# A transformer block with modulated layer norms on one core: the loads and the modulation at its start are staged anew, and the written-out order is set again

## Chip, core and metric

One core of a Trainium2 chip. The metric is the device time of one execution in microseconds. The kernel before took 1821.68 us, the median of three runs (1820.12 to 1823.28).

## What is computed

The input x is 4 batch elements of 1024 tokens with 256 features, all in float32. The reference, cut to what matters:

```python
mod = (silu(c) @ wmod).reshape(4, 6, 1, 256)
sa, ca, ga, sb, cb, gb = (mod[:, i] for i in range(6))      # one row per batch element
ga, gb = sign(ga) * max(|ga|, 0.25), sign(gb) * max(|gb|, 0.25)
h = layernorm(x) * (1 + ca) + sa
q, k, v = h @ Wq, h @ Wk, h @ Wv                             # 16 heads of 64
out = softmax(causal(q k^T / 8)) v
x = x + ga * (out @ proj_w.T + proj_b)
h = layernorm(x) * (1 + cb) + sb
g, u = fp4(h) @ fp4(w_gate).T, fp4(h) @ fp4(w_up).T          # 704 hidden features
x = x + gb * (fp4(silu(g) * u) @ fp4(w_down).T)
```

fp4 quantizes and dequantizes blocks of 16 values. The reshape of q, k and v mixes heads and tokens: 128 rows of x give everything that one "pair" of the kernel needs, two groups (g = 0, 1) of a causal attention of 1024 positions. There are 32 pairs, 8 for each batch element.

## The kernel before, in words

**Stages.** Each engine runs `step` for pair -1, 0, 1, ... 33 (function `run`). In the step of pair p TensorE does the scores and values of pair p, the query, key and value projections and the first maxima of pair p+1, the transposition of h of pair p+2, and what comes behind attention (output projection, feed-forward) of pairs p-1 and p-2. A step has 160 ticks. Five tables (`PE_AT`, `ACT_AT`, `DVE_AT`, `POOL_AT`, `SP_AT`) say at which tick of its step each engine does each piece; a tick above 160 belongs to the next step. The tables set only the order of the instructions on each engine. What waits for what is written with semaphores, and an engine that waits holds up all that stands behind it. The stage that is called the first stage below is the step of pair -1 (it projects pair 0), the second stage is the step of pair 0.

**Products in two parts.** A float32 product is made of three fast ones: each matrix is split into a high part (ScalarE's copy, `split_hi`, L636; `evac_hT`, L646; `evac_qk`, L660) and a low one (VectorE's subtraction, `split_lo`, L826; `lo_hT`, L850; `lo_qk`, L858). The products are at L1058, L1060 and L1062 (`three`). A projection unit (`project`, six of them: two of q, two of k, two of v) makes 512 columns; then ScalarE copies them (L674), TensorE transposes them (`trans_qk`, L1087), ScalarE and VectorE split them, and only then the next unit may overwrite the bank `pS`.

**Maxima.** For each of the 8 query tiles of a group TensorE makes the scores (`max_scores`, L1110) and VectorE their row maxima (`maxima`, L868). TensorE transposes the eight columns (`trans_max`, L1117), ScalarE negates them (`evac_m`, L681) and a DMA puts them beside q (L478). The scores proper (`scores`, L1131 and L1133) then have them subtracted, ScalarE takes the exponential (L689), GpSimd masks, TensorE multiplies with v (`values`, L1153).

**Prologue.** SyncE's queue issues every load. It loads c, both halves of `wmod` (L382) and the bias row, all on the semaphore `in_mod`; then x of pair 0 and six chunks of 0.5 MB with the query, key and value weights (`load_weights`, L412), each as two halves of 64 partitions, into three staging places (`PLACE`: two in `area`, one in `rows2`), where a place is loaded again once its chunk has been split. TensorE makes all 1536 columns of the modulation (L1022), VectorE turns them into six rows per batch element (`modulation_rows`, L799 to L809), and the queue writes them 8 times over to DRAM (`mod_scr`, L558), from where each pair reads its two rows (L429) and its four rows (L439) spread over 128 partitions. GpSimd multiplies and adds the first two (L591, L593), TensorE transposes h (`trans_h`, L1051). The remaining chunks are loaded, quantized (`quantize_weights`, ten operations of VectorE, L772 to L785), transposed (`trans_weights`, L1038) and split in the first two stages, at the ticks of "prepare" and "quant_w". They are PW (two chunks of the output projection), GU (three of gate and up) and WD (two of down). TensorE waits ahead of its first transposition until all six chunks of q, k and v are split.

## Time and profile before

| | |
|---|---|
| median of three runs | 1821.68 us |
| the profiled execution | 1820.79 us |
| its span | 1819.1 us |
| TensorE products busy | 1703.8 us, 94% of the span |
| TensorE weight loads busy | 1529.0 us, 84% |
| VectorE busy | 1383.6 us, 76% |
| ScalarE busy | 727.8 us, 40% |
| GpSimd busy | 218.2 us, 12% |
| DMA | 149.01 MB, mean 82 GB/s |
| first projection of pair 0 starts | 43.39 us |
| maxima of pair 0 (end of the first stage) transposed | 100.65 us |
| maxima of pair 1 (end of the second stage) transposed | 160.35 us |

The span is the time from the first to the last instruction of the profiled execution. Busy shares are means over stages with different limits, so the rows further down show single stages and places.

### The profile page before, as it was taken

To read this page: it belongs to the slowest core of one execution; us is meant where nothing else is said; L and a number is where in the kernel's file an instruction comes from. 1 tells how busy PE (TensorE), PEld (TensorE's weight loads), DVE (VectorE), ACT (ScalarE), POOL (GpSimd) and SP (SyncE) were. 2 spreads that over 40 slices of the span, in tenths; PEclk is the share of its full clock that TensorE was granted. 3 is DMA by queue.
4 is the path that set the end of the run, shared out by engine and by line. 5 is a ranking of instruction groups with operands and counts; after the bars stand their busy time and mean duration, and the time that the engine had idled before them with its cause. 6 is when DMAs were issued, how large, how long until landed. Compare 5 with 4: busy or idle time off the path is not lost.

```text
span 1819.1 us, 31921 instructions
## 1 busy us (share of the span) xinstructions
PE 1703.8 (94%) x11390; PEld 1529.0 (84%) x11390; DVE 1383.6 (76%) x3383; ACT 727.8 (40%) x1430; POOL 218.2 (12%) x521
## 2 busy tenths in 40 slices
PE   2479999999999999999999999999999999999984
PEld 1368888988989989888889898889898888898983
DVE  4666878778777787787878877878787778788764
ACT  2233444444444444443444444444444444444420
POOL 1001111111111111101111111011111110111000
PEclk7678999999999999999999999999999999999996
DMA  7113332333333323333323233233222332332210
GB/s 151 52 46 98 84 77 72 91 86 87 85 97 77 78 76 91 85 85 88 97 74 79 79 91 85 83 91 96 73 77 82 91 85 79 94 95 72 68 51 31
DMA packets 196310, 149.01 MB, mean 82 GB/s; under 512 B 154360, under 2 KB 168696, under 8 KB 194104
## 3 DMA queue, kind: packets, MB, share of 16 engines
q1 hardware_dynamic: 196152, 146.98, 31.1%
q8 instruction: 90, 1.47, 0.3%
q14 instruction: 68, 0.56, 0.1%
HBM read 75.17 MB, written 37.95 MB: 62 GB/s over the span
## 4 chain that ended last, share of the span: by engine, by line
PE 88%; DVE 6%; DMA 3%; issue 2%; SPq 1%; ACT 1%; POOL 0%; DVEq 0%; POOLq 0%; ACTq 0%
PE po L1153 23%; PE mx L1110 9%; PE sT L1131 8%; PE sT L1133 8%; PE pF L1058 6%; PE pS L1058 6%; PE pS L1060 5%; PE pF L1060 5%; PE pF L1062 5%; PE pS L1062 5%; PE pS L1087 3%; DVE mx L868 2%; PE pF L1173 1%; DMA area<-v_scr 1%; PE mx L1117 1%
## 5 line engine op out<-in xcount | busy, mean ns | idle before, releaser
L1153 PEld LDWEIGHTS po<-area 128*128 128x128 f32 x4608 | 696.4, 192 | 41.1 <-DMA area<-v_scr 3.8
L1153 PE MATMUL po<-area 128*128 128x65 f32 x4608 | 664.2, 259 | 3.1 <-DMA area<-v_scr 2.6
L689 ACT ACTIVATE area<-sT 128x512 f32<-128x512 f32 (+1 forms) x640 | 344.1, 555 | 404.4 <-PE sT L1133 402.8
L868 DVE CUSTOM_DVE_ANT_0 mx<-mx,mask_b 128x128 f32<-128x128 f32 (+7 forms) x512 | 389.7, 767 | 139.2 <-PE mx L1110 132.2
L1131 PE MATMUL sT<-q_st,k_st 128*128 128x512 f32 (+3 forms) x768 | 293.3, 388 | 2.0 <-DMA q_mx<-m_rows 1.8
L1133 PE MATMUL sT<-q_mx,k_one 65*128 65x512 f32 (+3 forms) x768 | 282.6, 376 | 0.0
L1110 PE MATMUL mx<-k_st,q_st 128*128 128x512 f32 (+3 forms) x768 | 272.7, 388 | 9.6 <-DVE m_col L868 9.1
L602 POOL TENSOR_SCALAR_AFFINE_SELECT area<-area 128x128 f32<-128x128 f32 (+1 forms) x384 | 133.5, 352 | 939.4 <-ACT area L689 939.2
L674 ACT COPY tok<-pS 128x512 f32<-128x512 f32 x192 | 112.2, 585 | 224.5 <-PE pS L1062 224.5
L1058 PE MATMUL pS<-w_hi,h_hi 128*128 128x512 f32 x384 | 172.1, 448 | 9.8 <-DVE q_st L858 5.5
L1110 PEld LDWEIGHTS mx<-k_st,q_st 128*128 128x128 f32 x768 | 144.2, 192 | 32.0 <-DVE m_col L868 17.0
L1060 PE MATMUL pS<-w_lo,h_hi 128*128 128x512 f32 x384 | 162.9, 424 | 0.0
L1062 PE MATMUL pS<-w_hi,h_lo 128*128 128x512 f32 x384 | 160.4, 418 | 0.0
L1131 PEld LDWEIGHTS sT<-q_st,k_st 128*128 128x128 f32 x768 | 146.9, 191 | 12.8 <-DMA q_mx<-m_rows 2.2
L1133 PEld LDWEIGHTS sT<-q_mx,k_one 65*128 65x128 f32 x768 | 147.5, 192 | 3.0
L858 DVE TENSOR_TENSOR k_one<-pS,k_st 64x512 fp32r<-64x512 f32 x128 | 88.1, 688 | 14.6 <-ACT k_st L660 10.5
L858 DVE TENSOR_TENSOR q_st<-pS,q_st 64x512 fp32r<-64x512 f32 x128 | 88.3, 690 | 7.5 <-ACT q_st L660 3.7
L1087 PE MATMUL pS<-ident,tok 128*128 128x128 f32 x512 | 91.1, 281 | 2.7 <-ACT tok L674 2.7
L660 ACT CAST q_st<-pS 64x512 fp32r<-64x512 f32 x128 | 78.2, 611 | 32.6 <-PE pS L1087 31.1
L1058 PEld LDWEIGHTS pS<-w_hi,h_hi 128*128 128x128 f32 x384 | 75.3, 196 | 17.6 <-DVE q_st L858 6.3
L660 ACT CAST k_st<-pS 64x512 fp32r<-64x512 f32 x128 | 77.7, 607 | 27.4 <-PE pS L1087 25.8
L1062 PEld LDWEIGHTS pS<-w_hi,h_lo 128*128 128x128 f32 x384 | 74.8, 195 | 13.8
(136 smaller groups left out, 2587.3 us busy)
## 6 DMA issues: line engine op xcount, KB each, us to landing
k_st<-k_st SPq DMA_DIRECT2D x32, 512.0 KB, 4.2
q_mx<-q_st SPq DMA_DIRECT2D x64, 256.0 KB, 4.8
v_scr<-tok SPq DMA_DIRECT2D x64, 256.0 KB, 2.1
area<-v_scr SPq DMA_DIRECT2D x64, 256.0 KB, 3.5
o_scr<-o_pos SPq DMA_DIRECT2D x128, 128.0 KB, 2.1
area<-o_scr SPq DMA_DIRECT2D x32, 512.0 KB, 3.2
rows<-mod_scr SPq DMA_DIRECT2D x32, 512.0 KB, 4.0
rows<-mod_scr SPq DMA_DIRECT2D x32, 256.0 KB, 4.3
```

What stands on the lines that cost most here:

```text
L660: a.copy(head_rows(dst[0:D, p.par, :], u, b), head_cols(b)).then_inc(qkhi_ok, 1)
L689: a.activation(probs[:, k % SLOTS, 0:UCOLS[u]], sT[:, k % 2, 0:UCOLS[u]], ACT.Exp, scale=SCALE).then_inc(exp_ok, 1)
L858: v.tensor_tensor(head_rows(lo, u, b), head_cols(b), head_rows(hi, u, b).bitcast(F32), ALU.subtract).then_inc(qklo_ok, 1)
L868: v.tensor_tensor_reduce(src, src, mask_b[:, (NT - 1 - t) * P:], 1.0, -3e38, ALU.add, ALU.max, accum_out=m_col[:, g, t:t + 1]).then_inc(mx ...
L1058: mm(dst, stat[0], mov[0], start=first, stop=False)
L1060: mm(dst, stat[0], mov[1], start=False, stop=False)
L1062: return mm(dst, stat[1], mov[0], start=False, stop=final)
L1087: last = tr(pS[:, j * P:(j + 1) * P], tok[:, j * P:(j + 1) * P], ident[:, :])
L1110: last = mm(mx[:, c0 + a:c0 + b], q, k_st[:, p.par, HD * g + a:HD * g + b], start=True, stop=True)
L1131: mm(sT[:, k % 2, o:o + n], k_st[:, p.par, ks], q_st[:, p.par, qs], start=True, stop=False)
L1133: last = mm(sT[:, k % 2, o:o + n], k_one[:, p.par, ks], q_mx[:, g, q0:q0 + n], start=False, stop=True)
L1153: last = mm(po[:, t % 4, :], probs[:, k % SLOTS, o + P * i:o + P * (i + 1)], v_pos[:, p.par, g, kt, :], start=(u in (0, 3) and i == 0), st ...
```

## The change

The columns of `wmod` are loaded in two parts: the 512 columns of the first two rows ahead of everything but c, the other 1024 after the query weights. The modulation is made in two parts as well (`modulation_rows1`, `modulation_rows2`), the second between the transposition of h and the first projection. Each part's rows go to DRAM once per batch element (`row1_scr`, `row2_scr`), and `rows1` and `rows2` are loaded with them only at each eighth pair. Weight chunks come in whole transfers of 128 partitions. Only the two query chunks are split in the prologue; key and value chunks are loaded after the first rows and split in the first stage, and a projection waits for its own chunks only. All tables have new numbers.

```diff
-    "m0": [138], "tok": [6, 12, 25, 62, 89, 120], "qk": [9, 19, 36, 66], "h": [146], "oT": [15, 24],
+    "m0": [141], "tok": [13, 21, 37, 57, 80, 86], "qk": [17, 31, 41, 62], "h": [122], "oT": [24, 32],
...
-    "prepare": [9, 52, 60, 61, 139, 219, 302],
+    "prepare": [10, 24, 25, 57, 145, 169, 228],
...
-        FIRST = 3 * EC
+        FIRST = EC
...
             for k in range(EC):
                 sp.dma_start(cT[:, 0, k, :], c[:, k * P:(k + 1) * P].rearrange("b p -> p b"),
-                             allow_slow_non_contiguous=True).then_inc(in_mod, 16)
-                sp.dma_start(area[:, 2048 + 6 * E * k:2048 + 6 * E * (k + 1)],
-                             wmod[k * P:(k + 1) * P, :]).then_inc(in_mod, 16)
-            sp.dma_start(pb_row[:, :], proj_b.partition_broadcast(P)).then_inc(in_mod, 16)
+                             allow_slow_non_contiguous=True).then_inc(in_mod[0], 16)
+            w_mod = area[:, 2048:2048 + 6 * E * EC].rearrange("p (k n) -> p k n", k=EC)
+            sp.dma_start(w_mod[:, :, 0:2 * E], wmod[:, 0:2 * E].rearrange("(k p) n -> p k n", p=P)).then_inc(in_mod[0], 16)
...
-                for r in range(i, i + m):
...
-                    for k in range(2):
-                        sp.dma_start(dst[cuts[k]:cuts[k + 1]], srcs[k]).then_inc(in_w[n % 4], 16)
+                for lo, hi, c0, c1, src in pieces(n):
...
+                    sp.dma_start(dst, src).then_inc(in_w[n % 4], 16)
...
             def load_rows1(p):
...
+                sp.wait_ge(row1_out, 16)
...
                 sp.dma_start(rows1[:, :, :].rearrange("p r e -> p (r e)"),
-                             mod_scr[p.index(), 0:2 * E].partition_broadcast(P)).then_inc(r1_in, 16)
+                             row1_scr[p.index() // PER_B].partition_broadcast(P)).then_inc(r1_in, 16)
...
+                if p.index() % PER_B == 0:
+                    sp.wait_ge(row2_out, 16)
+
+                    sp.wait_ge(prep_lo, split_count(len(CH)))
+                    sp.dma_start(rows2[:, :, :].rearrange("p r e -> p (r e)"),
+                                 row2_scr[p.index() // PER_B].partition_broadcast(P)).then_inc(r2_in, 16)
...
             for n in range(FIRST):
                 load_weights(n)
-                if n == 5:
-
-                    sp.wait_ge(prep_dve, MOD_STEPS)
-                    for rows, to in zip(mod_rows, (slice(0, 4 * E), slice(4 * E, 6 * E))):
-                        sp.dma_start(mod_scr.rearrange("(b r) n -> b r n", b=B)[:, :, to],
-                                     rows.unsqueeze(1).to_broadcast([B, PAIRS // B, rows.shape[1]])
-                                     ).then_inc(rows_out, 16)
-
-            sp.wait_ge(rows_out, 32)
+
+            sp.wait_ge(prep_dve, MOD_A)
+            sp.dma_start(row1_scr, mod_row1).then_inc(row1_out, 16)
+            sp.dma_start(w_mod[:, :, 2 * E:6 * E], wmod[:, 2 * E:6 * E].rearrange("(k p) n -> p k n", p=P)).then_inc(in_mod[1], 16)
             load_rows1(Pair(0, 0))
+            for n in range(FIRST, 3 * EC):
+                load_weights(n)
+            sp.dma_start(pb_row[:, :], proj_b.partition_broadcast(P)).then_inc(in_pb, 16)
+            sp.wait_ge(prep_dve, MOD_STEPS)
+            sp.dma_start(row2_scr, mod_row2).then_inc(row2_out, 16)
...
-            act.wait_ge(in_mod, 80)
+            act.wait_ge(in_mod[0], 48)
...
-            split_lo(0)
-            split_lo(1)
-            modulation_rows(prep_chain)
+            modulation_rows1(prep_chain)
...
-            split_lo(2)
-            split_lo(3)
             statistics1(Pair(0, 0))
-            split_lo(4)
+            split_lo(0)
             normalize1(Pair(0, 0))
-            split_lo(5)
+            split_lo(1)
+            modulation_rows2(prep_chain)
             lo_hT(Pair(0, 0))
...
-            pe.wait_ge(prep_lo, split_count(FIRST))
-            pe.wait_ge(ones_ok, 2)
-
...
+                if p.index() == 0 and u % 2 == 0:
+                    pe.wait_ge(prep_lo, split_count(EC * (u // 2 + 1)))
...
             for _ in trans_h(Pair(0, 0)):
                 pass
+            pe.wait_ge(in_mod[1], 16)
+            modulation(512, sT[0:B, 1, :])
+            modulation(1024, mx[0:B, 0:512]).then_inc(prep_pe, 1)
             run(step, pe)
```

How the order moves, at three places. First TensorE at its start, before (`sT<-area,cT` and `mx<-area,cT` are the modulation, `pS<-ident,xs` the transposition of h, `pF<-ident,area` the transposition of an output-projection chunk, `pS<-w_hi,h_hi` the first product of a projection):

```order
L1022 MATMUL sT<-area,cT 4x512 x4
L1022 MATMUL mx<-area,cT 4x512 x2
L1051 MATMUL pS<-ident,xs 128x128
L1053 MATMUL pS<-ident,xs 128x128
L1038 MATMUL pF<-ident,area 128x128 x8
L1058 MATMUL pS<-w_hi,h_hi 128x512
```

And after the change:

```order
L1046 MATMUL sT<-area,cT 4x512 x2
L1076 MATMUL pS<-ident,xs 128x128
L1078 MATMUL pS<-ident,xs 128x128
L1046 MATMUL sT<-area,cT 4x512 x2
L1046 MATMUL mx<-area,cT 4x512 x2
L1083 MATMUL pS<-w_hi,h_hi 128x512
```

The last four of the six modulation products now stand behind the transposition of h, and the transposition of weights stands no longer ahead of the first projection.

Second, VectorE from the low part of h on (`w_lo` and `pw_lo` are splits of weight chunks, `q_st<-pS,q_st` the split of a query unit, `k_one<-pS,k_st` that of a key unit, `amax<-area` the first operation that quantizes a gate chunk), before:

```order
L850 TENSOR_TENSOR h_lo<-pS,h_hi 128x256
L826 TENSOR_TENSOR pw_lo<-pF,pw_hi 128x4x128 x4
L858 TENSOR_TENSOR q_st<-pS,q_st 64x128x4 x2
L772 TENSOR_REDUCE amax<-area 128x64
L774 TENSOR_SCALAR qsc<-amax 128x64
L776 TENSOR_SCALAR qrs<-qsc 128x64
L777 RECIPROCAL qrs<-qrs 128x64
L778 TENSOR_TENSOR area<-area,qrs 128x1024
```

And after the change:

```order
L875 TENSOR_TENSOR h_lo<-pS,h_hi 128x256
L853 TENSOR_TENSOR w_lo<-rows,w_hi 128x1024
L853 TENSOR_TENSOR w_lo<-area,w_hi 128x1024 x2
L883 TENSOR_TENSOR q_st<-pS,q_st 64x128x4 x2
L853 TENSOR_TENSOR w_lo<-rows,w_hi 128x1024
L883 TENSOR_TENSOR q_st<-pS,q_st 64x128x4 x2
L853 TENSOR_TENSOR pw_lo<-pF,pw_hi 128x4x128 x2
L883 TENSOR_TENSOR k_one<-pS,k_st 64x128x4 x2
L853 TENSOR_TENSOR pw_lo<-pF,pw_hi 128x4x128 x2
L883 TENSOR_TENSOR k_one<-pS,k_st 64x128x4 x2
L792 TENSOR_REDUCE amax<-area 128x64
```

The quantization of the first gate chunk (`amax<-area`) moves from behind the first query unit to behind the second key unit, and the splits of key and value chunks come in between.

Third, TensorE in a later step, from the last maxima of a pair (the rows `mx<-k_st,q_st 128x512`) to their transposition (`mx<-ident,m_col`), before; `po<-area` are products with v and `pF<-ident,hq` the transposition of the hidden layer:

```order
L1110 MATMUL mx<-k_st,q_st 128x512
L1153 MATMUL po<-area 128x65
L1110 MATMUL mx<-k_st,q_st 128x512
L1153 MATMUL po<-area 128x65
L1051 MATMUL pS<-ident,xs 128x128
L1153 MATMUL po<-area 128x65
L1053 MATMUL pS<-ident,xs 128x128
L1153 MATMUL po<-area 128x65
L1227 MATMUL pF<-ident,hq 128x128 x3
L1117 MATMUL mx<-ident,m_col 8x128
L1153 MATMUL po<-area 128x65 x8
```

And after the change, from the row that follows the two products of the last maxima and the first matrix of the transposition of h and one product with v, to the transposition of the maxima:

```order
L1078 MATMUL pS<-ident,xs 128x128
L1182 MATMUL po<-area 128x65
L1256 MATMUL pF<-ident,hq 128x128
L1182 MATMUL po<-area 128x65
L1256 MATMUL pF<-ident,hq 128x128
L1182 MATMUL po<-area 128x65
L1256 MATMUL pF<-ident,hq 128x128
L1160 MATMUL sT<-q_st,k_st 128x256
L1182 MATMUL po<-area 128x65
L1162 MATMUL sT<-q_mx,k_one 128x256
L1182 MATMUL po<-area 128x65
L1144 MATMUL mx<-ident,m_col 8x128
```

Three more products with v (six instead of three) and two score products of 256 columns (`sT`) now stand between the last maxima and their transposition.

## Rows read from the trace of the kernel before

**Rows 1.** Waits of TensorE, 200 to 1750 us: releaser, us in total, times, longest

```profile
PE mx L1117 <- DVE m_col L868: 12.8, 30, 0.6
```

**Rows 2.** Windows: busy time by engine (instructions), then granted clock, DMA share, GB/s

```profile
82.00:101.00 19.00, 12.03 (x35) 8.32 (x35) 10.40 (x27) 2.34 (x4) 2.01 (x3) 0.68 0.35 91
...
144.00:155.00 11.00, 10.51 (x39) 9.36 (x39) 6.74 (x14) 1.79 (x3) 0.00 (x0) 0.54 0.16 43
...
212.00:1746.00 1534.00, 1517.72 (x10411) 1375.99 (x10410) 1211.80 (x3021) 651.55 (x1288) 192.09 (x465) 1.00 0.32 84
```

**Rows 3.** Timeline to 45 us: start, length, engine, line, tiles, [idle before <-releaser]

```profile
9.55 0.21 ACT L627 ACTIVATE cT<-cT 128x8 f32<-128x8 f32 x1 [7.46 <-DMA pb_row<-in_L_attn_proj_b_dram]
...
10.22 6.00 PE L1022 MATMUL sT<-area,cT 128*4 128x512 f32 x8 [10.22 <-DVE cT L794]
...
16.06 1.88 PE L1022 MATMUL mx<-area,cT 128*4 128x512 f32 x4
...
17.98 1.39 DVE L799 COPY area<-sT 4x512 f32<-4x512 f32 x2
...
23.35 0.41 DVE L809 SCALAR_TENSOR_TENSOR hq<-xr,hq 4x256 f32<-4x256 f32 x1
...
27.24 0.65 SPq L558 DMA_DIRECT2D mod_scr<-hq  x1
...
35.81 0.33 SPq L429 DMA_DIRECT2D rows<-mod_scr  x1
...
41.17 0.45 PE L1051 MATMUL pS<-ident,xs 128*128 128x128 f32 x1 [23.23 <-POOL xs L593]
...
43.39 0.78 PE L1058 MATMUL pS<-w_hi,h_hi 128*128 128x512 f32 x1
```

**Rows 4.** DMA issues by size: count, KB each, median us to landing

```profile
o_scr<-o_pos SPq DMA_DIRECT2D x128, 128.0 KB, 2.1
...
area<-in_L_wmod_dram SPq DMA_DIRECT2D x2, 768.0 KB, 5.7
```

**Rows 5.** Timeline of TensorE, 60 to 77 us

```profile
60.50 1.97 PE L1038 MATMUL pF<-ident,area 128*128 128x128 f32 x8 [12.15 <-DVE area L785]
...
69.01 0.79 PE L1058 MATMUL pS<-w_hi,h_hi 128*128 128x512 f32 x1 [2.19 <-DVE q_st L858]
...
75.92 0.79 PE L1058 MATMUL pS<-w_hi,h_hi 128*128 128x512 f32 x1 [2.18 <-DVE k_one L858]
```

**Rows 6.** Timeline of VectorE: first and last of the ten operations quantizing one chunk

```profile
51.68 1.22 DVE L772 TENSOR_REDUCE amax<-area 128x64 f32<-128x1024 f32 x1 [0.39 <-DMA area<-in_L_ffn_w_gate_dram]
...
59.22 1.22 DVE L785 TENSOR_TENSOR area<-area,qsc 128x1024 f32<-128x1024 f32 x1
```

**Rows 7.** Timeline of the second stage, 100 to 161 us

```profile
100.65 0.38 PE L1117 MATMUL mx<-ident,m_col 128*8 128x128 f32 x1 [1.27 <-DVE m_col L868]
...
103.23 0.79 PE L1131 MATMUL sT<-q_st,k_st 128*128 128x512 f32 x1 [1.31 <-DMA q_mx<-m_rows]
...
110.50 0.89 DVE L772 TENSOR_REDUCE amax<-hq 128x44 f32<-128x704 f32 x1 [3.45 <-DMA hq<-in_L_ffn_w_down_dram]
...
115.58 0.80 PE L1058 MATMUL pS<-w_hi,h_hi 128*128 128x512 f32 x1 [2.26 <-DVE q_st L858]
...
160.35 0.27 PE L1117 MATMUL mx<-ident,m_col 128*8 128x128 f32 x1 [0.45 <-DVE m_col L868]
```

**Rows 8.** Timeline around the last maximum of one later pair

```profile
835.05 0.48 PE L1110 MATMUL mx<-k_st,q_st 128*128 128x512 f32 x1
...
837.03 0.27 PE L1117 MATMUL mx<-ident,m_col 128*8 128x128 f32 x1 [0.42 <-DVE m_col L868]
...
837.14 1.90 PE L1153 MATMUL po<-area 128*128 128x65 f32 x16
...
837.34 0.27 ACT L681 ACTIVATE m_rows<-mx 8x128 fp32r<-8x128 f32 x1
...
840.49 0.45 PE L1131 MATMUL sT<-q_st,k_st 128*128 128x512 f32 x1
```

More of the change, by code:

```diff
@@ L36 @@
 PAIRS = B * T // P
+PER_B = PAIRS // B
 KB = HD // P
@@ L335, in staged, with pieces @@
             return area[:, PLACE[n] * 1024:PLACE[n] * 1024 + 1024]
+        def pieces(n):
+            kind, i, m = CH[n]
+            if kind == "W":
+                return [(0, P, 0, HD, (Wq, Wk, Wv)[i // EC].rearrange("h (c e) d -> c e h d", e=P)[i % EC])]
+            if kind in ("PW", "WD"):
+                w = (proj_w if kind == "PW" else w_down)[i * P:(i + 1) * P, :]
+                return [(0, P, 0, w.shape[1], w)]
+            out = []
+            r = i
+            while r < i + m:
+                row = r * P
+                if row < FF < row + P:
+                    cut, c0 = FF - row, (r - i) * E
+                    out.append((0, cut, c0, c0 + E, w_gate[row:FF, :].rearrange("(r p) e -> p r e", r=1)))
+                    out.append((cut, P, c0, c0 + E, w_up[0:P - cut, :].rearrange("(r p) e -> p r e", r=1)))
+                    r += 1
+                    continue
+                w, row = (w_gate, row) if row < FF else (w_up, row - FF)
+                k = min(i + m - r, (FF - row) // P)
+                out.append((0, P, (r - i) * E, (r - i + k) * E, w[row:row + k * P, :].rearrange("(r p) e -> p r e", p=P)))
+                r += k
+            return out
         def loaded(n):
-            return 32 * sum(m for k, (_, _, m) in enumerate(CH) if k <= n and k % 4 == n % 4)
+            return 16 * sum(len(pieces(k)) for k in range(n + 1) if k % 4 == n % 4)
         def split_count(n):
@@ L1121, in scores @@
                 k = UNITS * g + u
+                if p.index() == 0 and k == 0:
+                    pe.wait_ge(ones_ok, 2)
                 if u == 0:
```

119 lines of the change are left out of this document (59 added, 60 removed), and 8 rows, old and new, of the table DVE_AT.

## The prediction

> **What bounds the kernel now.** I read the page first, then the windows, then the timelines of the places where TensorE is not full. From 212 to 1746 us TensorE is busy for 1517.7 of 1534 us at a granted clock of 1.00 [rows 2], and its longest cause of waits there is one thing: 30 waits of 0.4 us, 12.8 us in all, for VectorE's last maximum [rows 1]. Everything else in that stretch is TensorE's own work. So the kernel has two places where time can go: the first 160 us, where TensorE starts late and waits much, and that one wait per pair. The end (1746 to 1819 us) is a serial chain of one pair's last stage; the new tables leave the sequence of its operations on each engine as it was, so I leave it alone.
>
> The profiled execution took 1820.8 us, 0.9 us under the median of the three runs (1821.7). The sum is made against 1820.8, and 0.9 added at the end.
>
> **A. The start, until the first projection.** Before: TensorE multiplies the modulation only at 10.22, since ScalarE waits for five loads together; the last of them is the projection's bias [rows 3]. VectorE finishes all six rows at 23.8, the rows go to DRAM at 27.2, come back from 35.8, the first transposition runs at 41.17 and the first projection at 43.39 [rows 3].
>
> After, in steps:
> - Only 0.5 MB of modulation weights stand ahead of the tanh. The trace has no such load; a small transfer lands in 2.1 us, 0.75 MB in 5.7 [rows 4]. Issued at about 1.7, it lands between 3.8 and 7.4; I take 6.0, as it is nearer to the large one. tanh and two small operations, 0.7 us as before (9.55 to 10.22): TensorE starts at 6.7.
> - Two multiplications are four of the records that rows 3 counts; the first eight take 5.84 us (10.22 to 16.06), 0.73 each, with the early ones slower; four take 2.9 to 3.4, and I take 3.4: until 10.1. A copy and an addition on VectorE, 1.0 us: 11.1.
> - The store of four rows: between 2.1 us (a small store [rows 4]) and the 8.6 us from 27.24 to 35.81, which held 64 pieces and queued behind weights [rows 3]. I take 2.3, since it has four pieces: the load is issued at 13.5. From that issue to the first transposition the old kernel needs 5.4 us (35.81 to 41.17); I add 0.7 for the second part of the modulation weights (1 MB), which now stands ahead of it in the same queue: 19.6. The other end of this step is 26.
> - Here the change adds a wait: TensorE now does the other four columns' multiplications between the transposition and the first projection, and VectorE makes the second set of rows before it splits the transposed h. 0.9 us of transposition, 5.8 us for eight records, then VectorE's 13 operations of 5.8 us (17.98 to 23.76 [rows 3]) less the copy and addition done earlier, 4.8 us, and 0.6 for the split: the first projection starts at 31.8.
>
> Gain 43.4 - 31.8 = **11.6 us**. Hidden: the key and value weights. They are issued from 14 us on, and only the last value chunk waits for a buffer that VectorE frees after 31.8; it is wanted 15 us later. What covers them is the 7 us per unit below.
>
> The page's rule on TensorE (the Trainium skill, TensorE: Matmul & The Clock Gate, Part 1) says that an idle array falls back to 1.2 GHz, and that sustained work brings 2.4 GHz back. The row shows the eight records at 5.8 us and the next four at 1.88 [rows 3], two paces, though the granted clock stands at 1.00 there. By the rule the second multiplication, after some ten idle us, is slow again and costs the 5.8 us of my sum; by the fast pace it would be 3.8 and the start 2 us earlier.
>
> **B. The first stage (the rest until the last maximum of pair 0, 100.65).** Before it takes 57.3 us (43.39 to 100.65). In it TensorE waits 12.2 us at 60.50 for the quantized gate chunk, which stands ahead of the second projection; after that each projection unit takes 6.9 us (69.01 to 75.92 [rows 5]), a chain TensorE, ScalarE, TensorE, ScalarE, VectorE. The new order puts the gate chunk behind all four query and key units (the second place shown with the change). So four units of 6.9 and 1.2 for one block of weight transpositions ahead of a unit's own: 28.8 us instead of 39.4. But then VectorE has both quantizations still to do, 8.8 us each (51.68 to 60.44 [rows 6]), with the maxima between them. In the old stretch from 82 to 101 it was busy 10.4 us with these maxima, two splits and the normalization [rows 2]; one split of 1.3 us leaves, about 1 us of gaps comes: 17.5 + 10.2 = 27.7 us. 28.8 + 27.7 + 0.2 = 56.7. Gain **0.6 us**: the 12 us wait is not saved, it comes late as a VectorE bound. Ends: the place in the order keeps the quantization out of VectorE's idle time before, so I allow 3 more; if the maxima interleave worse with it, it loses 4.
>
> **C. The second stage (100.65 to 160.35, 59.7 us).** Its start waits for the same copy of the maxima, 2.6 us (100.65 to 103.23), also in the new kernel. Then VectorE waits 3.45 us for the first down chunk, and TensorE for VectorE at 115.58 [rows 7]: the load was placed at tick 59 of the stage, now at tick 9, straight behind the load of v. That gives 3.4. And from 144 to 155 TensorE was busy 10.5 us at a clock of 0.54 [rows 2]; at full clock that is about 5.3 us less. I take half of it, 2.7, since the new order also has waits there (a down chunk's transpositions now stand ahead of the last key unit on both TensorE and ScalarE). Gain **6.1 us**, between 0 and 11.
>
> **D. Each later pair.** The last of eight maxima starts on TensorE at 835.05, its two matrices end near 835.37, VectorE needs 1.3 us, and the transposition waits 0.42 until 837.03 [rows 8]. 1.74 us are needed from the maximum's last product to the transposition. In the new order two score products of 256 columns and three more value products lie between (the third place shown with the change). Eight value products, which are 16 records, take 1.9 us [rows 8], 0.24 each; a score product of 256 columns takes about half of the 0.32 of the 512 columns at 835.05, 0.16: 1.0 us more, where 0.42 are wanted. VectorE comes later too, as one reduction of the hidden layer stands ahead of the maximum, 0.5 us; it ends about 2.5 us after the second up product, and TensorE has 3.1 us of work there. So the wait goes. What is late next is the split of the hidden transpose for the down product; it follows the maximum by 1.9 us and has 1.8 us of TensorE's work to hide under, starting 0.4 us early. I take all of the **12.8 us**, with 0 and 12.8 as ends (a new wait in its place is a rival).
>
> **At nothing:** 56 fewer row loads, 22 MB of 149 in all: the DMA share is 0.32 in the long stretch [rows 2], and what TensorE waits for there is not a load [rows 1]. Larger weight transfers: same bytes, fewer issues, under the wait for VectorE in B. The DMA page's rule of engines (the Trainium skill, DMA: Bandwidth & Descriptors, how many engines (k)) says that a copy runs on the largest number up to 16 that divides the slowest dimensions. By it a half of 64 partitions already used all 16, so merging halves gives nothing, and the old store of rows, outermost dimension 4, ran on four of them, which is a reason for its 8.6 us; the new store has the same four but one row each, so 2.3 us stands.
>
> **Sum:** 11.6 + 0.6 + 6.1 + 12.8 = 31.1. 1820.8 - 31.1 + 0.9 = 1790.6, say **1791 us**.
>
> **Rivals.**
> 1. Another wait takes the place of the one in D (VectorE is late by its extra reduction, or ScalarE). For it: VectorE has only some 0.4 us to spare there. Against: the chain counted above. 1791 + 12.8 = 1804.
> 2. The first two stages give nothing or lose: VectorE-bound in B by 4 more, C at 0, since the clock stays low. For it: the clock was 0.68 in 82 to 101 and 0.54 in 144 to 155 [rows 2]. 1791 + 0.6 + 4 + 6.1 = 1802.
> 3. They give more: full clock through the second stage (C at 11) and A's second multiplication 2 us faster: 1784.
> 4. Slower than before. ScalarE's copy of the transposed h now stands ahead of the last exponential and of the negated maxima (in the tables: h at 122, m0 at 141), and waits there for its transposition. The maxima's copy must be in place for the next pair's first scores: 2.6 us are needed from the transposition of maxima (100.65 to 103.23 [rows 7]), 3.5 us are there now (837.03 to 840.49 [rows 8]), about 3.1 in the new order. A wait begins once the negated maxima start 0.5 us later than the 0.3 us after the transposition of rows 8 (837.34), and it outweighs the 31 us of gains from 1.5 us on: with 1.7 us the wait is 1.2 per pair, 30 of them 36 us: 1791 + 36 = 1827. Against: the transposition of h is issued 2 us ahead of the maxima's.
> 5. The change does not do what it says: the first rows still come back late, as their store queues behind the query weights (26 instead of 19.6 in A): 1797. I count it with the forecast.
>
> **How the numbers follow.** Forecast 0.57, rival 1 0.16, rival 2 0.13, rival 3 0.07, rival 4 0.04; rivals 1 and 2 with further losses, which come near the old time, 0.03. The range from 1779 (rival 3, with the first load 2.2 us earlier in A and 3 more from B) to 1807 (rival 1 or 2 with some of the other's loss) leaves out less than 2 in 10. About 0.2% (3.6 us) is what a measurement of this kernel can tell from no change. Faster by more than that: 0.93; within it 0.03; slower 0.04.
>
> **What would show it.** A: the first projection near 32 us, the first transposition near 20. B: TensorE at its half pace with units of 7 us, then VectorE without gaps from 61 to 89; the transposition of pair 0's maxima near 89. C: the same of pair 1 near 142, no wait for the down weights. D: no row of 30 waits for the column of maxima, and 51.6 us from pair to pair instead of 52.1. The prediction is wrong if a wait of over 0.3 us comes back once per pair, or if the maxima of pair 1 are transposed after 150.

## The result and the profile after

The changed kernel takes 1759.87 us (median of 4 runs, 1754.63 to 1761.37); the kernel before, beside it, 1821.26 (1820.12 to 1823.28). The ratio is 0.966 with a 95% interval of 0.965 to 0.967: 61 us faster, where 31 were forecast, and 19 us below the low end of the range. The sign was right, the size was not, and the runs say which step missed: D, the steady pairs. The trace of after comes from an execution with a span of 1759.6 us, against 1819.1. Its busy times on the page:

```profile
PE 1675.5 (95%) x11390; PEld 1522.8 (87%) x11390; DVE 1382.4 (79%) x3383; ACT 740.7 (42%) x1430; POOL 232.5 (13%) x521
```

Four places of the two traces carry the whole difference. The table sets TensorE's start of the same product in both (the last maximum's transposition of a pair closes each stage), in us:

```
                                        before     after    gain of the stretch    forecast
first projection (A)                     43.39     31.92          11.5               11.6
maxima of pair 0 transposed (B)         100.65     86.89           2.3                0.6
maxima of pair 1 transposed (C)         160.35    137.70           8.9                6.1
last transposition of maxima (D)       1746.20   1687.04          36.5               12.8
end of the span                        1819.1    1759.6            0.3                0
```

**The start.** First TensorE in the timeline of after, then the DMA queue (start, duration, engine, line, operation; in brackets the idle time before and its releaser):

```profile
7.00 3.58 PE L1046 MATMUL sT<-area,cT 128*4 128x512 f32 x4 [7.00 <-DVE cT L814]
20.22 0.45 PE L1076 MATMUL pS<-ident,xs 128*128 128x128 f32 x1 [9.64 <-POOL xs L613]
20.46 0.42 PE L1078 MATMUL pS<-ident,xs 128*128 128x128 f32 x1
20.81 3.58 PE L1046 MATMUL sT<-area,cT 128*4 128x512 f32 x4
24.18 2.33 PE L1046 MATMUL mx<-area,cT 128*4 128x512 f32 x4
31.92 0.77 PE L1083 MATMUL pS<-w_hi,h_hi 128*128 128x512 f32 x1 [5.41 <-DVE h_lo L875]
```

```profile
11.71 0.34 SPq L576 DMA_DIRECT2D row_scr<-hq  x1
13.13 0.34 SPq L444 DMA_DIRECT2D rows<-row_scr  x1
```

These answer to [rows 3]. The store of four rows lets the load be issued 1.4 us behind it, where the 64 pieces took 8.6. The second multiplication, after 9.6 idle us, is slow again in its first four records: 0.84 us each (20.81 to 24.18). The next four take 0.58 on average (2.33 us), because the pace changes within them.

**The first and second stage.** Busy time by stretch of before and of after (us, then busy time and instructions of PE, PEld, DVE, ACT and POOL, TensorE's granted clock, DMA share, GB/s); each has the first stage and the second:

```profile
43.40:100.65 57.25, 29.68 (x92) 20.54 (x91) 35.80 (x58) 12.18 (x22) 2.01 (x3) 0.62 0.19 51
100.65:160.35 59.70, 51.29 (x270) 44.23 (x271) 40.79 (x83) 20.63 (x41) 8.81 (x15) 0.80 0.25 61
```

```profile
31.90:86.90 55.00, 32.30 (x99) 23.11 (x99) 39.72 (x62) 12.84 (x22) 2.72 (x3) 0.59 0.30 84
86.90:137.70 50.80, 45.76 (x275) 39.27 (x274) 41.56 (x84) 22.04 (x42) 6.33 (x14) 0.90 0.26 67
```

In the second stage TensorE was idle for 8.4 us and is now for 5.0: 3.4 less. Its busy time fell by 5.5 us for the same work, at a granted clock of 0.90 in place of 0.80. The two make 8.9. This stage differs from trace to trace: run 1 below, with the same start and the same order in these two stages, gains 4.8 in B and 6.8 in C, at a clock of 0.85 in the second stage. B and C together gain 11.2 here and between 8.9 and 12.2 in the traces of runs 1 and 9 to 12, which have this part almost alike.

**The steady stretch.** TensorE's waits in after from 160 to 1700 us (total, times, longest), answering to [rows 1]:

```profile
PE po L1182 <- DMA area<-v_scr: 3.7, 6, 0.9
PE pF L1083 <- DVE t_lo L908: 1.4, 1, 1.4
PE mx L1137 <- DVE m_col L893: 0.9, 1, 0.9
PE sT L1160 <- DMA q_mx<-m_rows: 0.5, 1, 0.5
```

And its busy time over the same 29.5 pairs (pair 2 on), of before and of after:

```profile
211.88:1746.20 1534.32, 1518.04 (x10412) 1376.31 (x10413) 1212.11 (x3021) 651.67 (x1289) 192.09 (x465) 1.00 0.32 84
```

```profile
188.00:1687.04 1499.04, 1492.80 (x10410) 1373.64 (x10410) 1210.71 (x3020) 663.19 (x1288) 207.21 (x465) 1.00 0.29 72
```

The wait of [rows 1] is gone and none replaces it. But the stretch is 35.3 us shorter, and idle time fell by only 10.0 (16.3 to 6.2). The other 25 us went out of TensorE's **busy** time, with the same products at the same granted clock of 1.00. This is what the forecast had no term for.

**What the busy time hides.** The duration of a product in the trace has a modelled end. A projection product of 512 columns is given 0.39 to 0.40 us, but the next starts 0.23 us later. So a product may start 0.16 us late and the profile shows no gap. Two such places of before, TensorE's timeline, and under it the work of VectorE and of ScalarE that the late products need:

```profile
856.92 0.40 PE L1060 MATMUL pS<-w_lo,h_hi 128*128 128x512 f32 x1
857.15 0.40 PE L1062 MATMUL pS<-w_hi,h_lo 128*128 128x512 f32 x1
857.56 0.39 PE L1058 MATMUL pF<-pw_hi,t_hi 128*128 128x256 f32 x1
857.78 0.28 PE L1060 MATMUL pF<-pw_lo,t_hi 128*128 128x256 f32 x1
857.90 0.28 PE L1062 MATMUL pF<-pw_hi,t_lo 128*128 128x256 f32 x1
...
865.96 0.40 PE L1131 MATMUL sT<-q_st,k_st 128*128 128x512 f32 x1
866.20 0.40 PE L1133 MATMUL sT<-q_mx,k_one 65*128 65x512 f32 x1
866.57 0.66 PE L1087 MATMUL pS<-ident,tok 128*128 128x128 f32 x4
```

```profile
856.82 0.69 DVE L883 TENSOR_TENSOR t_lo<-pF,t_hi 128x512 fp32r<-128x512 f32 x1 [0.29 <-ACT t_hi L701]
...
865.93 0.59 ACT L674 COPY tok<-pS 128x512 f32<-128x512 f32 x1 [0.92 <-PE pS L1062]
```

From 856.92 to 857.15 is the normal step of 0.23; then 857.15 to 857.56 is 0.41, 0.18 late, and 857.56 to 857.78 is 0.22 where 0.12 is normal. From 866.20 to 866.57 is 0.37, 0.13 late. None has a bracket. Two of the three are waits: VectorE's split ends at 857.51 and ScalarE's copy at 866.52, each 0.05 us ahead of the late product. The third is not one: the product at 857.78 waits for no semaphore. It stands behind one that waited, and is late after it.

So I took every product's distance to the next product's start in 27 steady pairs, and set it against the distance in the places where nothing disturbs it: 60, 119, 148, 176 and 232 ns for fast products of 128, 256, 320, 384 and 512 columns, 112 ns for each record of a value product or of a transposition (both are plain float32; a value product has two records). "Own" is the sum of such distances, taken by neighbourhood as well (a fast product behind a value product has its own undisturbed distance); the rest is what starts late, in us per pair:

```
kernel                       pair     own    late by over 0.2   0.035 to 0.2 (places)
before                      52.12   49.51         0.64             1.92 (24)
after                       50.88   49.35         0.14             1.30 (18)
```

What is missing to the pair's time, 0.04 and 0.09, is differences below 35 ns. The same products, undisturbed, would take some 49.4 us. Before lost 2.6 us per pair to late starts, and the profile shows 0.55 of them as idle (16.3 us in 29.5 pairs). The new order takes away 0.50 in long ones and 0.62 in short ones. It also takes 0.16 off own, but that is no more than what the choice of the undisturbed distances leaves open (by another choice after's own is 0.1 above before's). Together this is 1.2 per pair, which over the 30.5 pairs of D is the 36.5.

A late start need not be a wait. The trace records when semaphores are raised, and a product that waited starts 44 ns behind. Of the short late starts of before, four have that mark: one behind VectorE's split and one behind ScalarE's copy, both above, and two behind VectorE's maxima. Together they are 0.5 us per pair. In after two of the four are left, 0.25 us. About half of the places wait for no semaphore at all, and part of these follow a product that waited. Four places, 0.38 us per pair, stand around the three products of 64 rows in the down projection and are the same in every version. So no order tried here takes all 2.6 us out.

The Trainium skill (Perfetto Trace Analysis, opening note) calls matmul busy time, as a measure of how close a kernel is to roofline, "a bad metric, because matmuls are pipelined". The trace agrees: TensorE was 99% busy in [rows 2], and 5% of each pair was late starts.

### The profile page after: what moved, and what is told of

Same layout as the page of the kernel before. It is cut to its first block, busy times and chain, and to the rows that moved or that the text cites. A ratio compares the mean times of both kernels' runs of the same rounds, so it can differ in the third digit from the quotient of the medians.

```text
span 1759.6 us, 31833 instructions
## 1 busy us (share of the span) xinstructions
PE 1675.5 (95%) x11390; PEld 1522.8 (87%) x11390; DVE 1382.4 (79%) x3383; ACT 740.7 (42%) x1430; POOL 232.5 (13%) x521
## 4 chain that ended last, share of the span: by engine, by line
PE 89%; DVE 4%; DMA 3%; issue 2%; SPq 1%; ACT 1%; POOL 0%; POOLq 0%; DVEq 0%
PE po L1182 24%; PE mx L1137 9%; PE sT L1162 8%; PE sT L1160 8%; PE pF L1083 6%; PE pF L1085 5%; PE pF L1087 5%; PE pS L1083 5%; PE pS L1087 5%; PE pS L1085 5%; PE pS L1114 3%; DMA area<-v_scr 2%; PE pF L1202 2%; PE pF L1256 1%; DVE mx L893 1%
## 5 line engine op out<-in xcount | busy, mean ns | idle before, releaser
L1182 PEld LDWEIGHTS po<-area 128*128 128x128 f32 x4608 | 673.7, 191 | 38.0 <-DMA area<-v_scr 8.3
L709 ACT ACTIVATE area<-sT 128x512 f32<-128x512 f32 (+1 forms) x640 | 351.6, 555 | 403.5 <-PE sT L1162 401.8
L1137 PE MATMUL mx<-k_st,q_st 128*128 128x512 f32 (+3 forms) x768 | 266.3, 385 | 17.1 <-DVE m_col L893 13.7
L622 POOL TENSOR_SCALAR_AFFINE_SELECT area<-area 128x128 f32<-128x128 f32 (+1 forms) x384 | 147.3, 387 | 825.5 <-ACT area L709 825.4
L1083 PE MATMUL pS<-w_hi,h_hi 128*128 128x512 f32 x384 | 163.4, 426 | 13.8 <-DVE h_lo L875 5.4
L1137 PEld LDWEIGHTS mx<-k_st,q_st 128*128 128x128 f32 x768 | 138.5, 192 | 32.6 <-DVE m_col L893 17.4
L1085 PE MATMUL pS<-w_lo,h_hi 128*128 128x512 f32 x384 | 156.9, 409 | 0.0
L730 ACT ACTIVATE hq<-pF 128x384 f32<-128x384 f32 x64 | 29.7, 465 | 199.8 <-PE pF L1087 199.8
L1114 PE MATMUL pS<-ident,tok 128*128 128x128 f32 x512 | 100.1, 279 | 2.0 <-ACT tok L694 2.0
L634 POOL TENSOR_TENSOR mv<-mv,mhalf 128x1 f32<-128x1 f32 x32 | 17.6, 549 | 551.2 <-DVE mv L928 551.2
```

Source lines behind the costliest of these rows:

```text
L622: g.affine_select(out=v, in_=v, compare_op=ALU.is_ge, fill=0.0, base=0, pattern=[[0, n], [1, P]], channel_multiplier=-1).then_inc(tri_ok, 1)
L709: a.activation(probs[:, k % SLOTS, 0:UCOLS[u]], sT[:, k % 2, 0:UCOLS[u]], ACT.Exp, scale=SCALE).then_inc(exp_ok, 1)
L1083: mm(dst, stat[0], mov[0], start=first, stop=False)
L1085: mm(dst, stat[0], mov[1], start=False, stop=False)
L1114: last = tr(pS[:, j * P:(j + 1) * P], tok[:, j * P:(j + 1) * P], ident[:, :])
L1137: last = mm(mx[:, c0 + a:c0 + b], q, k_st[:, p.par, HD * g + a:HD * g + b], start=True, stop=True)
```

## The experiments

Two kernels hold two sets of the order's tables: one for the first two steps of the loop (pair 0's projection; pair 0's attention with pair 1's projection), one from the third on.

**1. The prologue and the first two stages alone**: the changed kernel, the old tables from the third step on (one store of results is three ticks earlier in the first set, so that the two sets join).

```
+FIRST_STEPS = 2
 def due(at, what, tick):
+    if STEP[0] - (tick >= TICKS) < FIRST_STEPS:
+        at = the new tables
     return [i for i, t in enumerate(at[what]) if t == tick]
```

> The changed kernel, with the old order from the third stage on (the first two stages, those that prepare the weights, keep the new order). Theory: the new prologue and the first two stages are worth what the two traces show at the transposition of pair 1's maxima, 160.35 against 137.70, 22.7 us, and all the rest of the gain is order: 1821.3 - 22.7 = 1798.6, between 1795 and 1802, with pairs of 52.1 us. Rival (the 56 fewer row loads, or the new code, make the steady pairs faster, not the order): pairs of 50.7 and 1760. My forecast's sizes would give 1821 - 18.3 = 1803.

Measured: 1797.56 us (ratio 0.987, 0.985 to 0.988), pairs of 52.15, within 1 us of what the theory said.

**2. The order alone, from the third stage on**: the kernel before, and the same switch the other way round.

> The kernel before, with the new order from the third stage on; its prologue, its first two stages and its row loads stay. Theory: the order alone is worth 1.3 to 1.4 us for each of some 29 pairs: 1821.3 - 39 = 1782, between 1778 and 1787, pairs of 50.7 us. My forecast's step D, only the one wait of 0.42 per pair: 1821.3 - 12.8 = 1808.5. Rival (row loads or code): 1821, pairs of 52.1. With the run before it in this call it also tells whether the two parts add up: their gains should sum to 61 within 4.

Measured: 1780.40 us (ratio 0.977, 0.976 to 0.979), pairs of 50.75. The two gains, 23.5 and 40.7, sum to 64, the whole change to 61, within the intervals. This kernel still loads its rows for every pair and by the old code; its pairs are as short as after's (50.88). So the fewer row loads are worth nothing in the steady stretch, and the order is worth 40 us, not 12.8.

**3. The shown wait alone.** The kernel before, one number:

```
-    "trans_max0": [154],
+    "trans_max0": [156],
```

> The kernel before, with one step moved: TensorE transposes the maxima two value units later (0.86 us of its own work later), and nothing else. It takes away the one wait that the profile shows, 12.8 us in all. Forecast's size of it: 1821.3 - 12.6 = 1808.7. Theory (distances from start to start put the same wait at 0.56 per pair, since the modelled end of the product ahead of it covers 0.15): 1821.3 - 16.5 = 1805. Rival (the wait moves to the next pair's first scores, which need the copy of the maxima 2.6 us after the transposition and now get some 3.1): 1815 to 1821. In none of the three does it reach the 39 us of the new order.

Measured: 1820.99 us (ratio 1.000, 0.999 to 1.001). No gain at all. The longest line of its waits, 200 to 1750 us, and one place of TensorE's timeline:

```profile
PE pF L1058 <- DVE t_lo L939: 12.7, 30, 0.5
```

```profile
837.47 0.27 PE L1117 MATMUL mx<-ident,m_col 128*8 128x128 f32 x1
837.58 1.00 PE L1153 MATMUL po<-area 128*128 128x65 f32 x8
839.00 0.39 PE L1058 MATMUL pF<-wd_hi,t_hi 128*128 128x256 f32 x1 [0.42 <-DVE t_lo L939]
```

The same wait, 0.42 and 30 times, now ahead of the down projection, whose operand VectorE splits 1.4 us behind the last maximum ([rows 8] has that maximum). The rival was right that it moves, but not where to.

**4. A second move on top of it**, meant to remove one unseen short wait:

```
-    "trans_qk": [15, 33, 53, 75],
+    "trans_qk": [15, 33, 53, 79],
```

> As the kernel with the maxima's transposition moved, and one more step moved: the transposition of the last key unit behind one more score unit. The profile shows no wait there, but its first product starts 0.13 us late in each pair by the distance from start to start. Theory (waits shorter than about 0.15 us lie under the modelled ends and still cost their time): 3.5 to 4 us less than the kernel without this second move, about 1801. Rival (what shows no idle time costs nothing): the same time as that kernel.

Measured: 1934.87 us (ratio 1.060, 1.056 to 1.064). Neither. Its main wait:

```profile
PE sT L1131 <- ACT area L689: 52.7, 27, 2.0
```

ScalarE keeps its order. Its copies of that unit stand ahead of exponentials, wait for the later transposition, and the exponentials, and TensorE's scores behind them, wait too. One step moved by one score unit on one engine costs 3.7 us per pair. Not all of that is the wait. Two pairs of this run, then a part of the second (columns as above):

```profile
381.60:436.00 54.40, 52.05 (x357) 47.12 (x356) 41.60 (x104) 22.35 (x45) 6.70 (x16) 1.00 0.31 81
436.00:496.00 60.00, 57.60 (x357) 52.53 (x355) 41.29 (x104) 22.35 (x45) 7.08 (x16) 0.89 0.27 73
470.00:483.00 13.00, 12.66 (x46) 11.68 (x47) 5.85 (x21) 3.10 (x7) 3.42 (x6) 0.50 0.29 61
```

Both pairs hold the same wait of 2 us. In the second the granted clock falls to 0.50 (1.2 of 2.4 GHz) during that wait and stays there for some 13 us, and the pair takes 5.6 us more. So the moved step costs 2.3 us where the clock stays up, and the lower clock the rest. As a test of short waits the run failed.

**5. Two consumers later**: as in 3, and the down projection behind the last value unit.

```
-    "trans_max0": [154],              "down": [159, 178],
+    "trans_max0": [156],              "down": [162, 178],
```

> The kernel before, with the maxima's transposition two value units later, as in the run that gained nothing, and now also the first half of the down projection some 0.6 us later (behind the last value unit and the next pair's first maximum). In the run with the first move alone the wait of 0.42 per pair came back at the down projection, on VectorE's split of the hidden transpose. Theory (VectorE is late by some 0.4 us at two successive points; both consumers must come later): the wait goes, 1821.1 less 12.6 (as the profile counts it) to 17 (as the starts count it) = 1804 to 1808.5. Rival (the wait moves on again, to the next pair's first scores, which now have some 2.7 us after the transposition of the maxima where 2.6 are needed): 1815 to 1821.

Measured: 1823.77 us (ratio 1.001, 1.000 to 1.002). The wait of 12.8 us is gone from the profile, the time is not. Part of it is now a third consumer of VectorE, the next pair's first projection; the rest shows in no wait:

```profile
PE pS L1058 <- DVE h_lo L850: 6.5, 22, 0.3
```

**6 and 7. One engine's new order alone**, TensorE's and VectorE's, from the third stage on.

> The kernel before, with the new order from the third stage on for TensorE alone; all other engines keep theirs. If TensorE's own sequence carries the gain: 1782. If a sequence is worth something only with those of the others: TensorE now asks for things that VectorE and ScalarE make in another order, waits of 0.5 to 2 us per pair appear, and it takes 1840 to 1950.

> The kernel before, with the new order from the third stage on for VectorE alone. If VectorE's sequence were what made TensorE wait: the wait of 0.42 per pair goes, 1805 to 1809. If the sequences only work together: no gain, 1821 to 1850, since VectorE now does work earlier or later than TensorE delivers it.

Measured: 1825.70 us (ratio 1.002, 1.001 to 1.004) and 1814.82 (0.996, 0.995 to 0.997). The main wait of TensorE's:

```profile
PE sT L1250 <- ACT area L808: 21.3, 58, 0.5
```

and of VectorE's:

```profile
PE mx L1236 <- DVE m_col L987: 12.8, 30, 0.6
```

VectorE's is the clean proof that unseen waits cost time: the line of [rows 1] stands unchanged at 12.8 us and 30 times, and the kernel is 6.5 us faster. By the starts its short late starts went from 1.92 to 1.69 us per pair, 7 us in 30 pairs. (The trace is of an execution of 1819.2 us; in it the steady stretch D is 4.2 us shorter than in before.) The two places that went are one wait and the product behind it. Before, TensorE's scores and next maxima, and VectorE's work:

```profile
792.87 0.28 PE L1133 MATMUL sT<-q_mx,k_one 65*128 65x256 f32 x1
793.14 0.50 PE L1110 MATMUL mx<-k_st,q_st 128*128 128x512 f32 x1
...
792.13 0.56 DVE L939 TENSOR_TENSOR t_lo<-pF,t_hi 128x384 fp32r<-128x384 f32 x1 [2.00 <-ACT t_hi L717]
792.95 0.14 DVE L868 DVE_READ_ACCUMULATOR2_ANT m_col<- 128x1 f32 x1
```

The same place with VectorE's new order:

```profile
793.31 0.28 PE L1252 MATMUL sT<-q_mx,k_one 65*128 65x256 f32 x1
793.43 0.40 PE L1229 MATMUL mx<-k_st,q_st 128*128 128x512 f32 x1
...
792.37 0.14 DVE L987 DVE_READ_ACCUMULATOR2_ANT m_col<- 128x1 f32 x1
```

Before, VectorE splits the hidden transpose first, the maximum ends at 793.09, and TensorE's product follows at 793.14, 0.27 us behind the one ahead of it. In the new order the split comes after, the maximum is done 0.9 us ahead, and the distance is 0.12.

**8. No interleaving of values**: the changed kernel, each value unit in one run.

```
-    fill = values(p, k // UNITS, k % UNITS)
+    rest(values(p, k // UNITS, k % UNITS))
```

> The changed kernel, with each value unit's products issued in one run, where they were laid one by one between the products of other steps; 41 changes from four-pass to one-pass products per pair become 15. Theory (the starts show that a value alone takes 140 ns and 83 more on the product behind it, one in a run 224, so a change costs nothing): TensorE's own floor stays at 49.4 us per pair within 0.2, and the time moves only by waits, 1755 to 1775. Rival (a change between the two kinds costs the 83 ns that the product behind it shows): 26 fewer, 2.2 us per pair, 1760 - 64 = 1696.

Measured: 1829.91 us (ratio to before 1.006, 1.003 to 1.008), 70 us slower than after. Both were wrong. Fewer changes between the kinds saved nothing: own time did not fall, it is 49.84, 0.5 more. And the theory had not counted what the interleaving hides: the other 1.3 to 1.4 us that a pair takes longer (52.71 for 50.88) are late starts. Its waits of 0.3 us come once per pair each (8.4 us on the column of maxima, 8.8 on an exponential):

```profile
PE sT L1160 <- ACT area L709: 8.8, 29, 0.3
PE mx L1137 <- DVE m_col L893: 8.4, 30, 0.3
PE po L1182 <- DMA area<-v_scr: 7.1, 11, 1.8
```

**9 to 12. Small parts of the change**, each undone or moved alone in the changed kernel: weight transfers cut into halves of 64 partitions; ScalarE's copy of h back at its old place; the first down weights at a late tick; and the load of v earlier.

```
9:   +  out += [(0, D, c0, c1, src[0:D]), (D, P, c0, c1, src[D:P])]
10:  -  "h": [122]                                  +  "h": [146]
11:  -  "prepare": [10, 24, 25, 57, 145, 169, 228]  +  [10, 24, 25, 57, 145, 205, 228]
12:  -  "v_load": [159]                             +  "v_load": [150]
```

> The changed kernel, with every whole weight transfer of 128 partitions cut into two of 64, as before the change. Theory and forecast (the larger transfers are worth nothing, since the same bytes move and the first stages wait for VectorE and ScalarE): 1759 to 1762. Rival (the number of transfers issued and landed in the first 60 us delays the first projection or the second gate chunk): 1763 to 1775.

> The changed kernel, with ScalarE's copy of the transposed h back at its old place, behind the last exponential and the negated maxima. Rival 4 said that the new place delays the negated maxima; if it costs anything, this kernel is faster than 1760. Theory (ScalarE has room, its copy is not waited for in either place): 1758 to 1762. If the copy's new place is part of what makes the steady pairs shorter, because the first projection of the next pair waits for its split: 1763 to 1800.

> The changed kernel, with the first down weights loaded in the second stage at tick 45 (before the change 59), where the new order has tick 9. Theory: the idle part of term C is this load; VectorE waits some 3.4 us for it again, and TensorE behind it: 3 to 4 us slower, 1763 to 1764. If TensorE's clock falls with that wait, as in the old second stage, 5 more: 1769. Rival (the load was hidden; the 8.9 us came from the order alone): 1760.

> The changed kernel, with the load of v back from DRAM nine ticks earlier in each pair, ahead of the results' work of SP at the end of the stage. TensorE waits for this load 3.7 us in 6 times in the whole run. If the load is late because of its place: 1756 to 1757. If the queue or its own time makes it late: 1760.

Measured: 1759.35, 1759.43, 1756.62 and 1757.90 us, ratios to before 0.966, 0.966, 0.965 and 0.965, all within 0.001 of the changed kernel's 0.966. The halves and the copy of h are worth nothing in either place. Numbers 11 and 12 cannot be told from nothing either: 2 or 3 us are inside the interval. Number 11 did not test what it was meant to. The DMA queue of after, then of number 11, behind the transposition of pair 0's maxima:

```profile
88.43 1.06 SPq L490 DMA_DIRECT2D area<-v_scr  x2
89.53 0.77 SPq L428 DMA_DIRECT2D hq<-in_L_ffn_w_down_dram  x1
```

```profile
89.48 1.67 SPq L490 DMA_DIRECT2D area<-v_scr  x2
91.20 0.58 SPq L428 DMA_DIRECT2D hq<-in_L_ffn_w_down_dram  x1
```

A tick is a place in a sequence, not a time. Nothing in that queue stood between ticks 9 and 45, so the load went out at the same place. Before the change it stood behind three more transfers and went out 4.8 us behind the transposition (105.46 in the old trace), now 2.6.

**13 to 15. Which engines it takes together**, from the third stage on, all else as before: TensorE and ScalarE; TensorE and VectorE; the three.

> The kernel before, with the new order from the third stage on for TensorE and ScalarE. TensorE's new order alone had 0.73 us per pair of new waits, for the exponentials. Theory (ScalarE is the missing partner): these go, most of the gain comes, 1782 to 1795; VectorE's old order leaves some waits for the maxima. Rival (any pair of engines out of step with the third gives it back): 1810 to 1830.

> The kernel before, with the new order from the third stage on for TensorE and VectorE; ScalarE keeps the old. Theory (ScalarE is the missing partner): the waits for the exponentials stay as with TensorE's order alone, 1815 to 1830. Rival (VectorE's is the missing one): 1782 to 1795.

> The kernel before, with the new order from the third stage on for TensorE, ScalarE and VectorE; the DMA queue and GpSimd keep the old. Theory (the queue and GpSimd have slack in the steady stretch): 1780 to 1784, all of the order's gain. Rival (the transfers of v, of the key copies and of the maxima have to move with the engines' work): 1790 or more, with TensorE's waits for a DMA.

Measured: 1783.57 us (ratio 0.978, 0.976 to 0.981), 1823.75 (1.001, 1.000 to 1.002) and 1780.99 (0.977, 0.975 to 0.978). The main wait of TensorE with VectorE, 212 to 1700 us, is again the one for exponentials, 20.6 us in 56 times. The whole list of TensorE with ScalarE:

```profile
PE po L1272 <- DMA area<-v_scr: 1.9, 4, 0.8
PE mx L1229 <- DVE m_col L987: 0.9, 1, 0.9
```

The steady pairs of all runs that bear on the order, as above, each from one trace:

```
new order for                us       pair     own  late over 0.2  0.035 to 0.2 (places)
nobody (before)            1821.1    52.12   49.51     0.64         1.92 (24)
VectorE                    1814.8    51.91   49.51     0.65         1.69 (22)
TensorE                    1825.7    52.25   49.35     1.37         1.41 (19)
TensorE, VectorE           1823.8    52.24   49.35     1.36         1.39 (18)
TensorE, ScalarE           1783.6    50.79   49.35     0.06         1.28 (17)
TensorE, ScalarE, VectorE  1781.0    50.79   49.35     0.05         1.28 (17)
all five                   1780.4    50.75   49.35     0.04         1.29 (17)
before, 1 consumer later   1821.0    52.17   49.46     0.69         1.93 (24)
before, 2 consumers later  1823.8    52.08   49.46     0.53         2.01 (23)
```

TensorE's new order takes 0.5 us of short late starts out of each pair by itself, and the wait for VectorE's last maximum too: that line is in the list of none of the three runs with TensorE's new order (6, 13, 14), though VectorE keeps its old order in 6 and 13. It pays it all back in new waits for exponentials. With ScalarE's new order these go, and 38.8 us are there (against before measured beside it, 1822.4), of 40.7 for the whole order. VectorE's adds 2.6 us, which is inside the intervals; the DMA queue and GpSimd nothing that can be measured. ScalarE's new order alone was not run.

## Why the prediction was wrong, point by point

- **What bounds the kernel**: "From 212 to 1746 us TensorE is busy for 1517.7 of 1534 us ... Everything else in that stretch is TensorE's own work." This is the premise that failed. Some 2 us of every pair in that busy time were late starts under modelled ends, and the new order took 0.6 of them out. The one wait that shows was also larger than shown: 0.42 us by its bracket, 0.58 by the starts (836.34 to 837.03, where 0.11 is normal).
- **A** held: 31.8 forecast, 31.92 measured, and each of its points in time came within 0.8 us (the multiplication at 7.00 for 6.7, the transposition at 20.22 for 19.6, the second multiplication 5.7 us for 5.8). The way from the load of the rows to the transposition took 1.0 more than worked out (13.13 to 20.22, 7.1 for 6.1), and the load was issued 0.4 earlier. The second multiplication was slow again, 0.84 us a record after 9.64 idle us. The Trainium skill (TensorE: Matmul & The Clock Gate, Part 1) says that an idle array falls back to 1.2 GHz; the trace agrees. The "1.00" that A reads beside the slow records is no granted clock, as the last section shows.
- **B** held in kind: after the units VectorE bounds the stage, busy 28.4 of the 30 us from 57 to 87. It gave 2.3 for 0.6, inside its own ends: the four units with their weight transpositions took 26.4 us (31.92 to 58.31) in place of 28.8, the rest 28.6 in place of 27.9.
- **C** gave 8.9 for 6.1. The idle part is the 3.4 that was worked out. The clock's part was put at 5.3 (10.5 us at 0.54 would give 4.8), halved to 2.7, and is 5.5 in this trace. That halving was an error is not shown, as C gave 6.8 in run 1 with the same two stages. That the earlier load makes the idle part is the reading of the two traces; the run meant to undo it did not delay the load, so it is not shown.
- **D** is the step that failed. "So the wait goes" came true, and TensorE's new order alone does it (run 6). But the price was that wait's alone: 12.8, with 12.8 as the upper end. The order in the steady stretch gave 36.5 in the trace: by the starts some 15 us of long late starts and 19 of short ones, which had no term. And to lay more work ahead of the transposition, which is all that D counts, is not enough: done alone, it gave 0 (run 3), and with the next consumer moved too, 0 (run 5). For that piece of the change rival 1 was the true outcome, and its wait came where D said "what is late next" and counted it as hidden. The 38.8 us come when TensorE and ScalarE are reordered together (run 13).
- **At nothing** held: the row loads in the steady stretch (run 2) and the larger transfers (run 9, 1759.35).
- **Rivals** 3 and 4: the clock of rival 3 came in part (0.90 in C), the faster second multiplication did not; the copy of h costs nothing at either place (run 10).
- **The range** took its upper gain from the first two stages only; the steady stretch was capped at the wait that the profile shows. The sign that was named, 51.6 us from pair to pair, came out as 50.9.

Not settled: what makes the short late starts that are no waits and follow none, and how much of the gain beyond the waits comes from them. Seventeen to nineteen places remain in every version with TensorE's new order. Run 4, meant for one place, changed too much. Why ScalarE's new order is what TensorE's needs is read from the waits for exponentials; which of its moved steps does it was not tried.

## What to carry to other kernels

When one engine is "99% busy" with pipelined products, take the distances from start to start and subtract the undisturbed distance. What is left over holds what a new order can win (here about half of it), and the view of waits lists only a part. Then look for work of another engine that ends just ahead of a late product: that tells waits from costs that no order removes. A wait that a producer causes by being late may reappear at the next consumer when one consumer is moved, as in runs 3 and 5, so look at all of them in a row; TensorE's whole new order did remove it, with the producer's left alone (run 13). And in a hand-written order the sequences of the engines are one object: of the new tables, TensorE's alone was worth 4 us less than nothing, VectorE's 6.5, and TensorE's with ScalarE's 39.

## What the runs showed of the hardware that was not expected

```profile
20.80:24.20 3.40, 3.40 (x6) 0.50 (x6) 0.00 (x0) 2.36 (x3) 0.00 (x0) 1.00 1.17 203
32.00:35.00 3.00, 2.82 (x6) 1.71 (x6) 3.00 (x3) 0.14 (x1) 0.00 (x0) 0.50 0.28 65
```
